# Order of the first transfers: x and a context piece ahead of the quantisation constants, the q and k bias behind the first weights

### Which function is being tuned?

```
x = x + matmul(fake_quant(layernorm(x), s1, z1), fake_quant(ctx, s2, z2))
x = x + attention(layernorm(x))            # 32 heads; qkv and output projection, 2048 wide, with biases
x = x + ffn(layernorm(x))                  # x @ W_base.T + b_base + 2 of 8 low-rank experts (rank 16)

fake_quant(t, s, z) = (clip(round(t / s + z), 0, 255) - z) * s     # s, z: one number each
```

### What does the change do?

SyncE issues x of batch 0 first, then context piece 0, then quant, then the rest as before. The bias of q and k is issued behind the first four weight pieces instead of behind context piece 7. VectorE computes the quantisation terms after the statistics of x of batch 0, and ScalarE takes the first square root before it waits for those terms.

```diff
         def _(sp):
-            sp.dma_start(quant[:, :], quant_in.partition_broadcast(P)).then_inc(quant_in_done, 16)
             sp.dma_start(x[:, 0, :], x_in[0, :, :]).then_inc(x_in_done[0], 16)
...
-            for slot in range(PIECES):
+            ctx_piece(0, 0)
+            sp.dma_start(quant[:, :], quant_in.partition_broadcast(P)).then_inc(quant_in_done, 16)
+            for slot in range(1, PIECES):
                 ctx_piece(0, slot)
             sp.dma_start(x[:, 1, :], x_in[1, :, :]).then_inc(x_in_done[1], 16)
             for slot in range(PIECES, CTX_SLOTS):
                 ctx_piece(1, slot)
-            sp.dma_start(qk_bias[:, :], qk_bias_in).then_inc(qk_bias_done, 16)
...
             for j in range(PIECES):
                 sp.dma_start(raw[:, j, :], qkv_pieces[0, j, :, :]).then_inc(weights_in[j], 16)
+            sp.dma_start(qk_bias[:, :], qk_bias_in).then_inc(qk_bias_done, 16)
...
-            act.wait_ge(quant_ready, 1)
-
             ln_root(1, 0)
+            act.wait_ge(quant_ready, 1)
             ctx_quantise(0)
...
-            quant_terms()
             dve.wait_ge(x_in_done[0], 16)
             for n in range(CH):
                 ln1_stats(0, n)
             ln1_start(0)
+            quant_terms()
             ctx_quantise(1)
             ln1_affine(0)
```

More of the change, by code:

```diff
@@ L343, in xT_round @@
                        .then_inc(xT_hi_ready, 1)
+            ln_root(1, 0)
             act.wait_ge(quant_ready, 1)
-            ln_root(1, 0)
             ctx_quantise(0)
```

### Where does the old version spend its time?

One profiled execution on the slowest core, in us unless ns is written; L12 is line 12 of the kernel. 1 busy time (PEld: TensorE's weight loads), 2 busy tenths in 40 slices (PEclk: granted clock), 3 DMA queues, 4 the chain that ended last, 5 costly groups with the idle time before them and its releaser, 6 DMA issues.

```text
span 592.5 us, 8560 instructions
## 1 busy us (share of the span) xinstructions
PE 557.1 (94%) x3450; PEld 468.5 (79%) x3450; DVE 326.5 (55%) x412; ACT 268.8 (45%) x329; POOL 40.1 (7%) x32
## 2 busy tenths in 40 slices
PE   0698788999999999999999999999999999999997
PEld 0244335899999998999989999888888888988886
DVE  4485577754766334663346643466185587497430
ACT  2696456433365443654436543355063263542310
POOL 5000000003400000000000000000000000019000
PEclk9999999999999999999999999999999999999999
DMA  8999998984653454534545445474247411867310
GB/s 331 422 419 423 421 420 331 342 335 175 242 185 143 155 201 164 192 142 149 197 159 202 142 146 186 168 279 143 71 173 302 164 39 38 307 261 252 103 37 35
DMA packets 19033, 127.32 MB, mean 215 GB/s; under 512 B 2368, under 2 KB 2368, under 8 KB 3904
## 3 DMA queue, kind: packets, MB, share of 16 engines
q1 hardware_dynamic: 18432, 122.78, 55.4%
q0 software_dynamic: 576, 4.19, 2.0%
HBM read 124.86 MB, written 2.10 MB: 214 GB/s over the span
## 4 chain that ended last, share of the span: by engine, by line
PE 87%; DMA 9%; DVE 1%; ACT 1%; SPq 1%; issue 0%; DVEq 0%
PE ps L954 44%; PE ps L973 31%; DMA ctx_raw<-ctx_pieces 5%; PE ps L899 5%; DMA raw<-qkv_pieces 4%; PE ps L1037 1%; PE ps L1060 1%; PE ps L1148 1%; PE ps L1047 1%; PE ps L913 1%; PE ps L1162 1%; DVE rows L595 1%; SPq L211 0%; DVE x L877 0%; ACT soft L318 0%; ACT w_hi L386 0%
## 5 line engine op out<-in xcount | busy, mean ns | idle before, releaser
L685 DVE TENSOR_TENSOR w_lo<-raw,w_hi 128x2048 fp32r<-128x2048 f32 x80 | 189.0, 2370 | 166.7 <-ACT w_hi L386 164.8
L386 ACT ACTIVATE w_hi<-raw 128x2048 fp32r<-128x2048 f32 (+1 forms) x84 | 155.9, 1859 | 192.6 <-PE ps L954 116.3
L973 PE MATMUL ps<-xT_hi,w_hi 128*128 128x256 f32 x512 | 146.5, 286 | 0.0
L973 PE MATMUL ps<-xT_lo,w_hi 128*128 128x256 f32 x512 | 144.8, 283 | 0.0
L973 PE MATMUL ps<-xT_hi,w_lo 128*128 128x256 f32 x512 | 144.8, 283 | 0.0
L954 PE MATMUL ps<-w_hi,xT_hi 128*128 128x512 f32 x256 | 100.4, 392 | 2.0 <-ACT w_hi L386 1.9
L954 PE MATMUL ps<-w_hi,xT_lo 128*128 128x512 f32 x256 | 99.7, 389 | 0.0
L973 PEld LDWEIGHTS ps<-xT_hi,w_hi 128*128 128x128 f32 x512 | 98.1, 192 | 1.3 <-issue 0.5
L973 PEld LDWEIGHTS ps<-xT_lo,w_hi 128*128 128x128 f32 x512 | 98.2, 192 | 0.0
L973 PEld LDWEIGHTS ps<-xT_hi,w_lo 128*128 128x128 f32 x512 | 98.2, 192 | 0.0
L954 PE MATMUL ps<-w_lo,xT_hi 128*128 128x512 f32 x256 | 97.7, 389 | 0.0
(11 more groups left out here) (115 smaller groups left out, 458.0 us busy)
## 6 DMA issues: line engine op xcount, KB each, us to landing
raw<-qkv_pieces SPq DMA_DIRECT2D x48, 1024.0 KB, 4.8
ctx_raw<-ctx_pieces SPq DMA_DIRECT2D x32, 1024.0 KB, 17.6
raw<-ow_pieces SPq DMA_DIRECT2D x16, 1024.0 KB, 4.8
raw<-base_pieces SPq DMA_DIRECT2D x16, 1024.0 KB, 4.9
x<-x_in SPq DMA_DIRECT2D x2, 1024.0 KB, 10.3
out<-x SPq DMA_DIRECT2D x8, 256.0 KB, 4.4
raw<-aw_pieces SPq DMA_DIRECT2D x4, 272.0 KB, 2.8
rows<-v_bias_in POOLq DMA_DIRECT2D x1, 1024.0 KB, 8.8
```

The lines of the kernel that those rows point to most:

```text
L386: act.activation(dst, src, ACT.Copy).then_inc(w_hi_ready, 1)
L685: dve.tensor_tensor(dst, src, hi, ALU.subtract).then_inc(w_ready, 1)
L973: ins = pe.matmul(ps[:, bank + t // 2, 256 * (t % 2):256 * (t % 2) + 256], wp[:, j, cols], a[:, kt, :], start=kt == 0 and n == 0 and t % 2 ...
```

### How fast was the old version?

| what | before |
|---|---|
| median of 3 runs | 594.02 us (593.95 to 594.37) |
| the profiled execution | 594.28 us, span 592.5 us |
| TensorE (PE) matmul busy | 557.1 us (94%) |
| VectorE (DVE) busy | 326.5 us (55%) |
| ScalarE (ACT) busy | 268.8 us (45%) |
| GB/s in the first eight slices of 14.8 us | 331 422 419 423 421 420 331 342 |
| PE busy in those slices, in tenths | 0 6 9 8 7 8 8 9 |
| share of the chain that ended last | PE 87%, DMA 9%, DVE 1%, ACT 1% |

### Faster or slower?

About level: a run takes 0.15% more time than it did.

| what | before | after |
|---|---|---|
| median | 594.37 us (593.95 to 594.70, 22 runs) | 595.25 us (594.57 to 595.64, 22 runs) |
| ratio to before | | 1.0015, 95% interval 1.0009 to 1.0022 |
| the profiled execution | 594.28 us, span 592.5 us | 595.18 us, span 593.4 us |
| PE, DVE, ACT busy | 557.1, 326.5, 268.8 us | 558.0, 326.7, 269.0 us |
| GB/s in the first eight slices | 331 422 419 423 421 420 331 342 | 306 425 420 421 422 421 347 324 |

The changed kernel is slower by 0.88 us. The slowdown is small (0.15%), but the interval of the ratio leaves out 1, and the time lies above the range of 592.6 to 594.2 us that was forecast.

What follows compares the result with a forecast made beforehand. The prediction took the kernel, where the change acts, to be bound by its transfers. Issuing x earlier gained 0.4 us, quant's and the bias's costs cancelled and the constants delayed nothing: 594.0 - 0.4 = 593.6 us, between 592.6 and 594.2.

Steps and rivals of the forecast that it cites:

- whatever brings the last of the first weight pieces forward: End of the one stream of 38 transfers of 1 MB: bringing its last weights forward brings the end forward equally.
- The 0.44 us forecast for issuing x first: Head of the stream: x issued at 0.76 instead of 1.20 us, so x and the stream come 0.44 us earlier.
- VectorE's constants are off the path: VectorE's wait for the second context piece: the constants take 1.2 us, fit into it and delay nothing.
- Both small transfers have 128 rows, so I let their costs cancel.: quant's cost on entering the stream was set equal to the q and k bias's on leaving it: net zero.
- the right way to the other side: Rival in the stream: bias costs nothing, quant up to 1.46 us; 594.02 - 0.44 + 1.46 = 595.0 us.
- Those 1.46 us: Fourth to fifteenth context piece: twelve transfers took 31.28 us against 29.82 at 2.485 each, with the bias in that stretch.

### Why was the prediction wrong?

**The main cause.** A gain of 0.4 us, to 593.6, was forecast, and the kernel lost 0.88. The change put quant, the four numbers of the quantisation, between two large transfers. quant is a broadcast: its 128 packets all read the same 16 bytes. In the middle of the stream of large transfers they stop it for about 2 us (9 GB/s in one microsecond, 156 in the next, where the stream otherwise moves over 420), and that stream brings the first weights, on which the end depends. With nothing else altered than the layout of quant, so that each packet reads a row of its own, the changed kernel took 593.36 us instead of 595.25: 1.89 us less, twice the slowdown that the change had.

**The sum, as the runs split it.** The order and the equal addresses were each tried with and without the other:

| median | quant first | x, context piece 0, quant; bias behind the weights | difference |
|---|---|---|---|
| quant from 128 rows of its own | 593.79 | 593.36 | -0.43 |
| quant from the same 16 bytes | 594.29 to 594.37 | 595.25 | +0.88 to +0.96 |
| cost of the equal reads | 0.50 | 1.89 | |

At the front of the line the reads cost 0.50 us (0.52 by the landing of the last first-weight piece). In the middle they cost 1.89. So 1.39 us of cost were taken on for an order that is worth 0.43, which leaves 0.96; the changed kernel, timed beside the kernel before, lost 0.88 against its 594.37. The medians come from separate groups of runs, in which the kernel before took 594.28 to 594.37, so these terms are known to about 0.1 us. That the price is smaller at the front because the first large transfer is only starting there fits the traces, in which at the front only 0.12 MB (the same 16 bytes) and 0.10 MB (own rows) have moved by 3.0 us, but no run tests that reason.

**What held.** The prediction said that whatever brings the last of the first weight pieces forward brings the end forward by the same amount. The start of ScalarE's split of that piece, the span of the profiled execution, and the rest of the span behind that start:

| kernel | split at | span | rest |
|---|---|---|---|
| before | 100.07 | 592.5 | 492.4 |
| changed | 100.95 | 593.4 | 492.5 |
| changed, quant from own rows | 99.03 | 591.4 | 492.4 |
| changed, bias put back | 101.05 | 593.5 | 492.5 |
| changed, quant on ScalarE's queue | 100.69 | 593.1 | 492.4 |
| changed, quant behind the fourth context piece | 100.74 | 593.2 | 492.5 |
| order of before, bias in quant's new place | 100.03 | 592.5 | 492.5 |
| order of before, quant from own rows | 99.55 | 592.0 | 492.5 |

In eight kernels the rest is the same to 0.1 us. The 0.44 us forecast for issuing x first was right as well, once the other cost is taken away (with own rows 0.43 between the medians of the two orders, 0.52 between their splits). That VectorE's constants are off the path also held: it had its second context piece late because the transfer was late (an idle time of 1.36 us that the transfer ended), not because of them. With quant first, the bias in quant's new place and the changed order of VectorE's and ScalarE's work, the kernel took 594.25 us, as before the change.

**The step that failed.** "Both small transfers have 128 rows, so I let their costs cancel." The price of entering the stream (quant) and of leaving it (the q and k bias) was put on the number of packets. The bias has as many, and it costs nothing: before the change nearly all of its packets passed in one microsecond (127 small ones) at 423 GB/s; with the bias alone put back the changed kernel took 595.25 us as without; and with the bias in quant's new place and quant at the front, 594.25 us, as before the change. So a term of 1.89 us was set against one of zero. The forecast did name the right way to the other side, quant costing up to 1.46 us in the stream and the bias nothing (595.0 us), but took it for unlikely and left it outside the range. That this rival comes within 0.3 us is in part luck: the price in the stream is above its 1.46, the 0.50 us saved at the front is not in its sum, and it starts from 594.02 us, the median of three runs, where 22 runs gave 594.37.

**A bound that bounded nothing.** Those 1.46 us came from a stretch of twelve transfers that took 31.28 us where 29.82 would do, and were held to be an upper price of the bias, since it stood there. In the changed kernel the bias is gone from it, and the same twelve transfers take 48.81 - 17.52 = 31.29 us. The stretch wasn't slow at all. The traffic of the kernel before from 16.61 to 47.89 us, and from 47.89 to 57.83 us, in which the four later ones landed:

```profile
DMA packets 1940, 13.15 MB, mean 420 GB/s; under 512 B 338, under 2 KB 338, under 8 KB 338
```

```profile
DMA packets 575, 4.19 MB, mean 421 GB/s; under 512 B 64, under 2 KB 64, under 8 KB 64
```

The rate is the same. Four pieces are 4.19 MB, but twelve are 12.58, and 13.15 MB were moved between those two landings; the 0.57 MB more take 1.36 us of the 1.46. With many transfers in flight, the time between two landings counted more than the pieces that landed. To which transfers the rest belongs isn't shown.

**Not all of x's gain is the order's.** In the changed kernel x came 1.11 us earlier, more than the 0.44 of issue. With quant from its own rows in the old order x came at 6.11 us instead of 6.65, so about half of the 1.11 us (0.54) belongs to the equal reads that no longer ran ahead of it.

**What stays open.** Which part of the path holds up equal reads (the memory, or the way to it) no run here shows. The rows of its own changed two things at once, the addresses that are read and the form of the transfer's source (a step of zero between partitions became one of 16 bytes); no run holds one fast and moves the other, so that the equal addresses themselves are the reason is likely but argued. Over 128 reads 1.89 us would be some 15 ns each; that is an estimate from the two medians, and how the cost grows with the number of rows or of bytes wasn't tried. Nor was any other broadcast of the kernel, such as the 1 MB bias of v.

### What carries over to other kernels?

A small broadcast isn't priced by its bytes or by its packets: look in the trace, in windows of half a microsecond, at what the stream does while it runs, and if it stands in the way of a stream on which the end depends, give it a source row per partition (2 KB here, laid out by the host) or leave it at the front, where it cost 0.50 us here instead of 1.89. When a stream sets the end, price every insertion by the landing of its last piece, and don't credit an earlier first piece until that last one has been looked at. Don't take two small transfers for alike because they have as many packets; before letting two unknown terms cancel, find the row in which one of them runs. And when landings seem slow, look at the GB/s between them before a cause is sought: here it was 420 all along.

### What did the runs show of the hardware that was not expected?

- A broadcast of 128 rows from the same 16 bytes held up the 16 transfer engines for about 2 us, in most of which the engines are recorded as idle and not as busy with small packets (a busy share of 0.06 in the first microsecond and 0.44 in the second; behind the fourth context piece 0.03 in the microsecond from 15 us). 128 rows of 16 bytes or of 128 bytes from different addresses passed at 410 to 423 GB/s.
- The hold-up isn't confined to a queue: from ScalarE's own queue the same broadcast took the stream of SyncE's down to 275 GB/s for 4 us and delayed x to 7.31 us. The Trainium skill, page "DMA: Bandwidth & Descriptors", section "Rules for kernel authors", says that a source may repeat (a broadcast). It is allowed, and these runs show what it cost here.
- With ScalarE's wait for the quantisation terms moved behind the square root, the load of its activation table (1.28 us) began at 0.74 us, beside the first transfers, and not at 9.69 us, though the square root itself waits for the same input in both kernels. With that order and quant first the kernel took 594.25 us against 594.28, so nothing was gained.
